# Six value units woven between first tiles and scores, and two of four exponentials moved behind the outputs' high part

**Profile.** How to read it: one execution, slowest core, us unless ns; L and a number is a source line. 1 busy time by engine, 2 the same in 40 slices (tenths; PEclk the granted TensorE clock), 3 DMA queues, 4 the chain that set the end, 5 groups by cost and what they waited for, 6 DMA issues and landing times.

```text
span 1333.7 us, 18669 instructions
## 1 busy us (share of the span) xinstructions
PE 1295.1 (97%) x6632; PEld 1083.1 (81%) x6632; DVE 818.0 (61%) x1518; ACT 587.1 (44%) x1748; POOL 621.5 (47%) x558
## 2 busy tenths in 40 slices
PE   7998999899999999999999999999999999999897
PEld 6876778788888888888888878888888888888676
DVE  4345340587777777777777654746565665656746
ACT  6445223244343434444444545655545545545510
POOL 4522323455555555555555435463564646544400
PEclk9999999999999999999999999999999999999999
DMA  6132124212111111111111330112121111211001
GB/s 226 56 105 86 57 72 166 71 40 56 36 52 40 48 41 48 40 48 40 49 40 41 93 89 33 48 48 80 32 72 48 56 57 43 77 54 50 25 0 63
DMA packets 56442, 80.82 MB, mean 61 GB/s; under 512 B 5024, under 2 KB 21664, under 8 KB 56352
## 3 DMA queue, kind: packets, MB, share of 16 engines
q1 hardware_dynamic: 56208, 79.38, 19.0%
q10 hardware_dynamic: 144, 0.26, 0.1%
HBM read 64.94 MB, written 14.68 MB: 60 GB/s over the span
## 4 chain that ended last, share of the span: by engine, by line
PE 91%; DVE 5%; ACT 2%; issue 1%; DMA 0%; POOL 0%; SPq 0%; DVEq 0%; ACTq 0%; POOLq 0%
PE ps L325 15%; PE ps L327 14%; PE ps L326 14%; PE ps L332 11%; PE ps L339 11%; PE ps L333 11%; PE ps L1033 8%; PE ps L1016 4%; PE ps L371 1%; ACT prob L1162 1%; DVE xTl L380 1%; PE ps L1617 1%; PE ps L1717 1%; DMA qT<-in_ctx 0%; DVE OTl L1309 0%
## 5 line engine op out<-in xcount | busy, mean ns | idle before, releaser
L332 PE MATMUL ps<-wouth,OTh 128*128 128x512 f32 x528 | 206.6, 391 | 4.7 <-ACT OTh L1170 2.7
L325 PE MATMUL ps<-xTh,wtl 128*128 128x512 f32 (+2 forms) x496 | 203.1, 410 | 3.3 <-DVE xTl L380 3.3
L333 PE MATMUL ps<-woutl,OTh 128*128 128x512 f32 x528 | 205.6, 389 | 0.0
L327 PE MATMUL ps<-xTh,wth 128*128 128x512 f32 (+2 forms) x496 | 194.6, 392 | 0.0
L326 PE MATMUL ps<-xTl,wth 128*128 128x512 f32 (+2 forms) x496 | 194.0, 391 | 0.0
L1413 POOL TENSOR_TENSOR prob<-prob,rsum 128x512 f32<-128x512 f32 x128 | 133.2, 1041 | 122.3 <-DVE rsum L1337 122.2
L1319 DVE TENSOR_TENSOR x<-ps,x 128x512 f32<-128x512 f32 x128 | 88.4, 691 | 156.3 <-PE ps L339 156.2
L1162 ACT ACTIVATE prob<-sm,nbias 128x128 f32<-128x128 f32 x256 | 99.8, 391 | 176.6 <-DVE nbias L1333 176.5
L1408 POOL TENSOR_TENSOR qT<-m 128x512 f32<-128x512 f32 x64 | 82.6, 1291 | 155.6 <-DVE m L1297 155.5
L1162 ACT ACTIVATE prob<-ps,nbias 128x128 f32<-128x128 f32 x256 | 90.5, 366 | 141.7 <-DVE nbias L1333 141.7
L339 PE MATMUL ps<-wouth,OTl 128*128 128x512 f32 x528 | 141.2, 389 | 0.0
(11 more groups left out here) (213 smaller groups left out, 2627.3 us busy)
## 6 DMA issues: line engine op xcount, KB each, us to landing
raw<-in_w_tile SPq DMA_DIRECT2D x91, 256.0 KB, 2.7
raw<-in_w_out SPq DMA_DIRECT2D x72, 256.0 KB, 2.6
v_kept<-qT SPq DMA_DIRECT2D x32, 256.0 KB, 2.1
VT<-v_kept SPq DMA_DIRECT2D x32, 256.0 KB, 3.4
raw<-in_w_val SPq DMA_DIRECT2D x16, 256.0 KB, 2.9
KT<-k_kept SPq DMA_DIRECT2D x16, 256.0 KB, 3.2
qT<-in_ctx SPq DMA_DIRECT2D x8, 256.0 KB, 6.0
x<-in_x SPq DMA_DIRECT2D x8, 256.0 KB, 6.1
```

The source lines that it names most:

```text
L325: pe.matmul(o, wl, xh, start=first, stop=False)
L327: return pe.matmul(o, wh, xh, start=False, stop=last)
L332: pe.matmul(o, wh, xh, start=(k == 0), stop=False)
L333: pe.matmul(o, *((wh, xl) if late == "stationary" else (wl, xh)), start=False, stop=False)
```

**Starting point.**

| what | value |
|---|---|
| time, median of 3 | 1335.09 us (1334.79 to 1335.26) |
| profiled execution's own time | 1336.17 us |
| its span in the trace | 1333.7 us |
| PE (TensorE) busy | 1295.1 us, 97% |
| VectorE, ScalarE, GpSimd busy | 818.0, 587.1, 621.5 us |
| chain that ended last | PE 91%, DVE 5%, ACT 2% |

**Computes.**

```python
# attention
q = (x @ wq).reshape(B, T, H, HD).transpose(0, 2, 1, 3)
k = (x @ wk).reshape(B, T, KV, HD).transpose(0, 2, 1, 3)
v = (x @ wv).reshape(B, T, KV, HD).transpose(0, 2, 1, 3)
q = q * cos + _rotate_half(q) * sin
k = k * cos + _rotate_half(k) * sin
scores = jnp.einsum('bhtd,bhsd->bhts', q, k) * (1.0 / np.sqrt(HD))
scores = jnp.where(mask, scores, -jnp.inf)
out = jnp.einsum('bhts,bhsd->bhtd', jax.nn.softmax(scores, axis=-1), v)
return out.transpose(0, 2, 1, 3).reshape(B, T, H * HD) @ wo
# cross attention: no rotation, no mask, keys and values from the context, biases on q, k, v and o
```

**Change tried.** Units 34 to 39 are no longer computed ahead of the first tiles: one follows each of the five tiles, and the last stands between the scores of steps 0 and 1. They use the banks pO and pY, and units 36 to 39 are staged in places 1 and 3 alone, so that places 0 and 2 are free for the query tiles. GpSimd waits for single places in place of all. The splits of the first output weights, on ScalarE and GpSimd, move from among the tiles to behind the first exponentials and probabilities, and the load of the values into VT moves ahead of the last stores. Apart from that, in the last group of the cross attention, at sequences 1 to 5, ScalarE does two of the four exponentials ahead of the outputs' high part and two behind it.

```diff
+WOVEN = LATE - 6
         def u_bank(u):
+            if WOVEN <= u < LATE:
+                return (pO, pY)[u % 2]
             return pY if u < 8 else pA[u % 2]
+        def place_of(u):
+            return (1, 3)[u % 2] if u >= LATE - STAGES else u % STAGES
+        def kept_of(p, u):
+            return 16 * sum(place_of(v) == p for v in range(u))
         def stage(u):
             if u < LATE:
-                return stages[:, u % STAGES, :]
+                return stages[:, place_of(u), :]
...
# pe_tile
             if not G.cross and j < 2:
-                pe.wait_ge(u_staged, LATE - 1 + j)
+                pe.wait_ge(u_staged, WOVEN - 1 + j)
# pe_values
+            if n == 0 and not G.cross:
+                pe.wait_ge(u_staged, LATE)
# pe_ahead
-            for u in range(X_UNITS + 4, LATE):
+            for u in range(X_UNITS + 4, WOVEN):
                 u_pe(pe, u)
             for t in range(REP + 1):
                 pe_tile(pe, G, (0, t, 0))
+                u_pe(pe, WOVEN + t)
             pe_scores(pe, G, 0)
+            u_pe(pe, LATE - 1)
             pe_scores(pe, G, 1)
# act_ahead
-            for u in range(X_UNITS, LATE):
+            for u in range(X_UNITS, LATE - 1):
...
-            for k in range(NO):
-                split_grouped_hi(act, out_chunk(G, 0, k))
             act_split_loaded_v(act, G, 0, 0)
             act_exps(act, G, 0)
+            u_act(act, LATE - 1)
+            split_grouped_hi(act, out_chunk(G, 0, 0))
+            split_grouped_hi(act, out_chunk(G, 0, 1))
             act_exps(act, G, 1)
+            split_grouped_hi(act, out_chunk(G, 0, 2))
+            split_grouped_hi(act, out_chunk(G, 0, 3))
# act_steps
+                around = G.cross and last and 1 <= b < B - 2
                 if n + 2 <= LAST:
-                    act_exps(act, G, n + 2)
+                    act_exps(act, G, n + 2, range(REP // 2 if around else REP))
...
                 act_out(act, G, n)
+                if around:
+                    act_exps(act, G, n + 2, range(REP // 2, REP))
# pool_rope
+            if g == 0 and t >= 3:
+                place = 2 * (t - 3) + half
+                pool.wait_ge(u_kept[place], kept_of(place, LATE))
# pool_ahead
-            u_all_kept(pool)
             for t in range(REP + 1):
                 pool_rope(pool, G, (0, t, 0))
-                if t < NO:
-                    split_lo(pool, out_chunk(G, 0, t))
             pool_split_loaded_v(pool, G, 0, 0)
             pool_norm(pool, G, 0)
+            split_lo(pool, out_chunk(G, 0, 0))
+            split_lo(pool, out_chunk(G, 0, 1))
             pool_rope(pool, G, (0, 0, 1))
             pool_norm(pool, G, 1)
             pool_rope(pool, G, (0, 1, 1))
+            split_lo(pool, out_chunk(G, 0, 2))
+            split_lo(pool, out_chunk(G, 0, 3))
# sp
+            u_all_kept(sp, X_UNITS + B)
+            sp_vals(sp, attn, 0, 0)
+            sp_vals(sp, attn, 0, 1)
             keep(range(35, LATE))
             u_all_kept(sp)
-            sp_vals(sp, attn, 0, 0)
-            sp_vals(sp, attn, 0, 1)
```

More of the change, by code:

```diff
@@ L669, in units_at @@
             return [LATE + b - 2] if not G.cross and g == GROUPS - 1 and b >= 2 else []
+        def place_of(u):
+            return (1, 3)[u % 2] if u >= LATE - STAGES else u % STAGES
+        def kept_of(p, u):
+            return 16 * sum(place_of(v) == p for v in range(u))
         def stage(u):
             if u < LATE:
-                return stages[:, u % STAGES, :]
+                return stages[:, place_of(u), :]
             return (m1[:, 0, :], m1[:, 1, :], m2[:, 0, :])[(u - LATE) % LATE_STAGES]
         def late_kept(p, u):
-            return u_kept[p], 16 * len(range(p, LATE, STAGES)) + 16 * len(range(LATE + p, u, LATE_STAGES))
+            return u_kept[p], kept_of(p, LATE) + 16 * len(range(LATE + p, u, LATE_STAGES))
         def u_act(act, u):
@@ L688, in u_act @@
             elif u >= STAGES:
-                act.wait_ge(u_kept[u % STAGES], 16 * (u // STAGES))
+                act.wait_ge(u_kept[place_of(u)], kept_of(place_of(u), u))
             if kind == "key":
@@ L703, in u_keep, with u_all_kept @@
                 dst = v_kept[n + (QUADS if kind == "xval" else 0), :, part, :]
-            kept = u_kept[u % STAGES] if u < LATE else u_kept[(u - LATE) % LATE_STAGES]
+            kept = u_kept[place_of(u)] if u < LATE else u_kept[(u - LATE) % LATE_STAGES]
             sp.dma_start(dst, stage(u)).then_inc(kept, 16)
-        def u_all_kept(eng):
-            for s in range(STAGES):
-                eng.wait_ge(u_kept[s], 16 * len(range(s, LATE, STAGES)))
+        def u_all_kept(eng, u=LATE):
+            for p in range(STAGES):
+                eng.wait_ge(u_kept[p], kept_of(p, u))
         class Grouped:
@@ L1152, in act_split_loaded_v, with act_exps @@
             act.activation(Vh[:, half * HB:(half + 1) * HB, :], four(VT[:, half, :]), ACT.Copy).then_inc(vt_hi[half], 1)
-        def act_exps(act, G, n):
+        def act_exps(act, G, n, heads=range(REP)):
             sf, u = G.soft, n % 2
[L1156 to L1159, removed]
+            if heads[0] == 0:
+                if n >= 2:
+                    act.wait_ge(G.turned, n - 1)
+                act.wait_ge(sf.bias, n + 1)
+            for h in heads:
                 c = slice(h * P, (h + 1) * P)
@@ L1163, in act_exps @@
                                    scale=SCALE, accum_out=esum[:, u, h:h + 1])
-            a.then_inc(sf.exp, 1)
+            if heads[-1] == REP - 1:
+                a.then_inc(sf.exp, 1)
         def act_out(act, G, n):
```

**After the run.** The kernel needs nearly the same time, 0.28% less.

The changed kernel took 1331.62 us (median of 7, 1330.53 to 1332.52), the kernel before 1335.26 us beside it (1334.79 to 1336.63): ratio 0.9972, 95% interval 0.9962 to 0.9982, or 3.7 us less. The profiled execution took 1330.53 us with a span of 1328.3 us; the span before was 1333.7 us, so the two traces lie 5.4 us apart, more than the medians.

| work | before | after | ahead by |
|---|---|---|---|
| staging of unit 33, the last unit ahead of what was moved | 222.26 | 220.26 | 2.00 |
| high part of the first transposed softmax | 265.35 | 259.04 | 6.31 |
| the same, last step of the second attention | 1258.69 | 1251.04 | 7.65 |
| first such split of the last stage | 1278.94 | 1273.27 | 5.67 |

What follows compares the result with a forecast made beforehand. The prediction took TensorE, 97% busy, to bound the kernel, so only its idle time and slow stretches could be saved. Its sum was 1335.1 - 4.2 - 1.0 = 1329.9 us, range 1328.2 to 1332.8 us.

Steps and rivals of the forecast that it cites:

- the weave: Entry to the first attention: a value unit behind the last query tile covers 2.7 of 3.6 us idle; gain 4.2 us.
- the exponentials: Last group of the second attention: two exponentials behind ScalarE's high-part copy bring it about 0.6 us earlier; gain 1.0 us.
- the first term: Entry to the first attention: about 0.9 us of idle TensorE stays and the clock stays up; gain 4.2 us.
- the second: Last group of the second attention: an earlier high-part copy shortens TensorE's five waits, 2.7 us in all; gain 1.0 us.
- The split of the 4.3 us: Entry to the first attention: 2.7 us of idle time covered; slow scores 1.0 us and a slow stretch 0.45 us saved.
- the output weights' splits: Moved behind the first scores: the first projection needs them only later; if they delay rotations or probabilities, 5.2 us.
- so I take 1.0 us: Last group of the second attention: four waits and half the longest covered, but late exponentials delay ScalarE's next turn; 1.0 us.
- The loop over ScalarE and VectorE: Last group of the second attention: almost as long as a step, so it limits the gain there to 1.0 us.

Runs made afterwards that it cites:

- the weave alone: The changed kernel with the four exponentials of the last group together again: 1332.48 us, ratio 0.9977 to the kernel before.
- the exponentials alone: The kernel before with only the four exponentials of the last group divided, two ahead and two behind: 1335.95 us, ratio 1.0004.

**Why the prediction was right in sum, and where it failed.**

The forecast was 1329.9 us (1328.2 to 1332.8), 4.2 us from the weave and 1.0 us from the exponentials; measured were 1331.62 us, 3.7 us less than the kernel before. In the traces that is the weave's 4.3 us less about 0.7 us: the first term held, the second did not, and the time lies in the range because the range was wide enough for that.

The main cause of the gain is the one value unit (twelve matmuls, 2.7 us) that TensorE computes while the last query tile is rotated. The forecast put the hole in front of the first scores at about 0.9 us instead of 3.62, and the clock behind it at full speed, together 4.2 us. The trace shows a hole of 0.91 us, the clock at 1.00 and 4.3 us gained. It is this unit: with it moved ahead of the tile, and everything else left as changed, the kernel took 1335.89 us for 1335.58 us before. With the weave alone it took 1332.48 us.

The split of the 4.3 us was right as well. Filling the hole of the kernel before with matmuls that nobody reads let the scores start no earlier, and still brought 1.6 us at the entry in the trace, the part that the clock had cost; the other 2.7 us are the hole. The time of that kernel doesn't show it: it took 1335.59 us for 1335.78 before, and in its trace the clock fell near the end instead and took the 1.6 us back.

That the output weights' splits would not be missed behind the scores held: TensorE waits for none of them in the trace. Its next wait, 0.57 us for a rotation two steps on, is in the trace before too.

The step that failed is "so I take 1.0 us" for the divided exponentials. The forecast had ScalarE's copy of the outputs' high part come earlier, and with it most of TensorE's five waits for that copy (2.7 us in all) go. This first half was right: the copies came earlier, four of five waits vanished, a step took 5.14 us instead of 5.30, and the last step began 1.3 us earlier. The loop over ScalarE and VectorE then set the pace, as the forecast had feared: from one step's first exponential (1233.41 us) to the next one's (1238.55) one of the two engines is at work almost without a gap. The sum stopped there. TensorE was now earlier in front of the last but one projection, but the addition on VectorE that it waits for was not earlier by as much: the norm ahead of it ran beside GpSimd's splits and took 1.43 us instead of 0.99. The Trainium skill, "SBUF — State Buffer", section "Who interferes with whom", says that a VectorE instruction of this kind (tensor_scalar) can need the ports that it shares with GpSimd, and that the later of the two then waits. The trace agrees with it: 0.99 us with GpSimd idle, 1.43 us beside its splits. The other traces repeat it: 0.99 and 1.00 us in the two more where GpSimd was idle, 1.46 and 1.47 us in the three more with the exponentials divided. No run took the splits away from the norm, so this cause is read from the traces and not tried. The hole grew from 2.04 to 2.49 us, the clock fell behind it, and the projection took 4.42 us instead of 2.82.

Against the trace of the kernel before, the net of the part is about 0.7 us lost (1.3 gained, 0.45 and 1.6 given back). With the exponentials alone the kernel took 1335.95 us for 1335.58, a ratio of 1.0004 (0.9995 to 1.0013). Against the weave alone it looks otherwise: there the clock fell behind the shorter hole too, so only the 0.45 us were given back, and the changed kernel is 0.8 us ahead in the traces and 0.9 us in the times, inside the intervals. What the part is worth thus hangs on whether the clock falls at the hole without it, about 0.7 us lost or 0.8 gained. That the longer hole causes the fall is shown: in all three traces in which a hole of 2.5 us stood there empty the clock fell behind it; with 1.95 us of matmuls in it that nobody reads, the clock stayed at 1.00 in the one trace, and the projection took 2.85 us. The time of that kernel, 1330.69 us, is 0.9 us below the changed one's and doesn't settle it by itself.

What stays open is how often the kernel before loses its clock at that hole of 2.04 us. It did not in its one trace; with the weave alone and with the filled entry the hole was as long and the clock fell. So in the traces of those two kernels part of what was gained at the entry, or all of it, is lost near the end, and whether the one follows from the other or was chance was not tried; there is one trace of each kernel.

**What to carry to other kernels.**

When a long chain on other engines stands between two stages of a TensorE-bound kernel, keep back independent TensorE work of that length and put it behind the last producer, not somewhere among the producers. Count a hole behind which the clock falls twice, once for its length and once for the slow work behind it (1.6 us here). And when a stretch is shortened, follow the gain to the next wait: if what it waits for does not come earlier too, the hole there grows and can cost more than was won.

**What the runs showed of the hardware.**

Behind a hole in TensorE's work the granted clock fell to half speed (0.50 at 86 to 89 us of the kernel before, matmuls starting 0.43 us apart instead of 0.23), or did not, and the longer the hole, the more often it fell. After the first 20 us the seven traces have more than ninety holes of 0.5 to 1.55 us, and none had a fall. At 2.04 to 2.05 us it fell in some executions and not in others: at 83 to 87 us in five of seven traces, in front of the last but one projection in two of three. At 2.49 to 2.51 us, in front of the same projection, it fell in three of three, at 3.62 us, at the entry, in three of three. The falls that were measured cost about 1.6 us each. That the same instructions behind the same hole run at 0.5 to 0.7 in one execution and at 1.00 in the next was not expected. Two traces of the same work can differ by such a fall, here by about 1.6 us at 85 to 91 us, that no change has caused: of the four changed kernels with woven units two fell there and two did not.
